# Turning the first LayerNorm's rows by DMA crossbar transfers instead of on TensorE

## The chip, the cores and the metric

The kernel runs as one program on the 8 cores of one Trainium2 chip. The time is device microseconds of the slowest core; three runs of the kernel before took 1695.48, 1695.77 and 1696.44 us, median 1695.77. A core has TensorE (PE; its weight loads are PEld), VectorE (DVE), ScalarE (ACT), GpSimd (POOL) and SyncE (SP), and 16 DMA engines. Transfers that SP issues go through the hardware queue q1, those that POOL issues through the software queue q0; both are served by the same 16 DMA engines.

## The reference

One transformer layer with the norm behind each half, on x of 4 x 8192 x 1024 (float32):

```
q, k, v = x Wq, x Wk, x Wv                      # 1024 x 1024 each
a = softmax(causal(q k^T / 32)) v Wo
x1 = layernorm(x + a)                           # no gain, no offset
H = gelu(x1 U1 V1 + b1);  out = layernorm(x1 + H U2 V2 + b2)   # ranks 256, width 4096
```

## The kernel before

Each core takes half of the query rows of one batch entry (every other block of 128 rows): 4096 rows in eight groups g = 0 to 7 of 512 rows, each group four row blocks j = 0 to 3 of 128 rows. The products Wq Wk^T / 32 (`m_sb`) and Wv Wo (`wvo`) are made once. For a group, z = M x (8 tiles, line 572) gives the left side of the scores; scores against 2g + 2 chunks of 512 keys (line 588), exponentials on ACT, TensorE transposes of the probabilities (line 604), sums over the keys with x itself (line 620), the product with `wvo` (line 693), LayerNorm, and the two low-rank products of the feed-forward half: p1 (line 724), hidden and down (lines 738, 746), and the last product (line 772).

The program is written by hand as one instruction stream for each engine, with semaphores between them. Around the change a group goes so. While TensorE runs line 693 for row blocks 0 to 3, DVE adds each block to x (line 1047), takes its statistics (lines 947 to 951), POOL turns the variance into a factor (line 385), and DVE writes the normed row block as bf16 into `x16` (line 955, `ln1_out`), counting the semaphore `x16` up by one. TensorE meanwhile makes six of the next group's eight z tiles. Then it turns the four `x16` blocks, 32 transposes of 128 x 128 with the identity `idb` into eight PSUM tiles "xt" (line 712), ACT copies these into `x1t` (line 879), TensorE makes the z tile 6, then p1 from `x1t`, then the z tile 7 and the feed-forward. In the last group there is no next group and so no z tile.

POOL, behind the factor of block 3, issues two casting loads of the keys that come two groups later, `xtb<-xt` (float32 to bf16, DRAM to DRAM, line 351) twice, 1 MB each, and `xnb<-xn` (line 354), 2 MB. It does so in groups 0 to 5; in groups 6 and 7 nothing is left to cast. In group 0 further casts, issued before, are still under way.

SP issues the loads of the scores' and values' operands from `xtb` and `xnb` into the five slots of `x_ring`, in the order in which TensorE will use them, each behind a wait for the slot's last use. In group 0 it also stores two turned chunks of x to DRAM (`xtb<-p_sb`, line 453), and behind TensorE's last "down" product it loads one chunk (`p_sb<-xtb`, line 468), which the fourth score chunk of group 1 reads.

All PSUM tiles but the accumulators share a ring of six banks in a fixed order that a table (`psum_numbers`) gives; a tile waits for the copy-out of the tile six places earlier.

Of the kernel before, what the change touches and what calls it, by code (L numbers as in the profile page):

```python
# [8 lines left out]
AF = mybir.ActivationFunctionType  # L9
# [6 lines left out]
NG = 8  # L16
RB = 6
# [24 lines left out]
def psum_numbers():  # L42

    ring, ring_out, acc, acc_out, count = {}, [], {}, [], {}

    def put(number, out, key, by):
        count[by] = count.get(by, 0) + 1
        number[key] = len(out)
        out.append((by, count[by]))  # L50

    def product(name, h, n_ring):
        for e in range(8):
            put(ring if e < n_ring else acc, ring_out if e < n_ring else acc_out, (name, h, e),
                name + ("_act" if e % 2 == 0 else "_dve"))

    def z(g, f):
        put(ring, ring_out, ("z", g, f), "z")

    def scores(g, ts):  # L60
        for t in ts:
            for j in range(4):
                put(ring, ring_out, ("s", g, t, j), "exp")

    def turned_x(g, c):
        for j in range(4):
            for h in range(2):
                put(ring, ring_out, ("xp", g, c, j, h), "xp_act" if h == 0 else "xp_dve")

    product("m", 0, RB)  # L70
    product("m", 1, RB)
    turned_x(0, 0)
    for f in range(6):
        z(0, f)
    turned_x(0, 1)
    for f in range(6, 8):
        z(0, f)
    scores(0, range(2))
    product("w", 0, 8)
    for g in range(NG):  # L80
        if g > 0:
            scores(g, range(1, 2 * g + 2))
        for c, j in turn_order(g):
            put(ring, ring_out, ("t", g, c, j), "turn_dve" if j % 2 == 0 else "turn_act")
        for e in range(8):
            put(acc, acc_out, ("av", g, e), "ot_act" if e % 2 == 0 else "ot_dve")
        if g == 0:
            product("w", 1, 8)
            turned_x(1, 0)
        for j in range(4):  # L90
            for h in range(2):
                put(ring, ring_out, ("wo", g, j, h), "x1")
        if g == 0:
            turned_x(1, 1)
        if g + 1 < NG:
            for f in range(6):
                z(g + 1, f)
        for j in range(4):
            for h in range(2):
                put(ring, ring_out, ("xt", g, j, h), "xt")  # L100
        if g + 1 < NG:
            z(g + 1, 6)
        for rc in range(2):
            put(ring, ring_out, ("p1", g, rc), "p1")
        if g + 1 < NG:
            z(g + 1, 7)
        for rc in range(2):
            put(acc, acc_out, ("q2", g, rc), "q2")
        for fc in range(32):
            put(ring, ring_out, ("h", g, fc), "gelu")  # L110
        if g + 1 < NG:
            scores(g + 1, range(1))
        for j in range(4):
            for h in range(2):
                put(ring, ring_out, ("f", g, j, h), "r2")
    return ring, ring_out, acc, acc_out
# [59 lines left out]
def build_program():  # L176
# [25 lines left out]
    with ctx:  # L202
# [36 lines left out]
        x16 = P[:, 0:4096]  # L239
# [17 lines left out]
        s_mv1, s_rs1, s_mv2, s_rs2, s_ln2 = S("mv1"), S("rs1"), S("mv2"), S("rs2"), S("ln2")  # L257
        out_of = {n: S("o_" + n) for n in (
            "m_act", "m_dve", "w_act", "w_dve", "xp_act", "xp_dve", "z", "exp", "turn_act", "turn_dve", "ot_act",
            "ot_dve", "x1", "xt", "p1", "q2", "gelu", "r2")}  # L260
        d_u1, d_v1, d_u2, d_v2 = S("d_u1"), S("d_v1"), S("d_u2"), S("d_v2")
        d_const = S("d_const")
        d_slot = [S(f"d_slot{i}") for i in range(SLOTS)]
# [1 line left out]
        d_cn = [S(f"d_cn{g}") for g in range(NG)]  # L265
        d_ms, d_ml, d_xo, d_c1 = S("d_ms"), S("d_ml"), S("d_xo"), S("d_c1")
        d_out, d_last = S("d_out"), S("d_last")
        s_const = S("const")
        cast_by = {n: S("s_" + n) for n in ("cast_act", "cast_dve")}
        d_wf8 = [S(f"d_wf8_{i}") for i in range(8)]  # L270
# [65 lines left out]
        def tile_full(eng, key):  # L336

            if key in RING:
                eng.wait_ge(s_full, RING[key] + 1)
                return ps[RING[key] % RB]  # L340
            eng.wait_ge(s_acc, ACC[key] + 1)
            return ps[RB + ACC[key] % 2]
# [61 lines left out]
        def _(s):  # L404
# [7 lines left out]
            def load_scores(g, t):  # L412
                c = score_chunks(g)[t]
                n, off = claim(("s", g, t))
                s.wait_ge(d_ct[c], 16)
                s.dma_start(out=ring[:, off:off + 4096], in_=xtb.ap()[c]
                            ).then_inc(d_slot[slot(n)], 16)
# [32 lines left out]
            def store_turned(c, src):  # L450
                s.wait_ge(out_of["xp_act"], 4 * (c + 1))
                s.wait_ge(out_of["xp_dve"], 4 * (c + 1))
                s.dma_start(out=xtb.ap()[c], in_=src).then_inc(d_ct[c], 16)
# [9 lines left out]
            load_scores(1, 2)  # L463
            for c in range(2, 4):
                store_turned(c, P[:, xt1 + (c - 2) * 4096:xt1 + (c - 1) * 4096])
            s.wait_ge(d_ct[1], 16)
            s.wait_ge(s_acc, ACC[("q2", 0, 1)] + 1)
            s.dma_start(out=P[:, c1:c1 + 4096], in_=xtb.ap()[1]).then_inc(d_c1, 16)

            def load_xo(g):  # L470
                s.wait_ge(d_out, 64 * g)
                for j in range(4):
                    s.dma_start(out=x1[:, j * 1024:(j + 1) * 1024],
                                in_=xo_d.ap()[4 * g + j]).then_inc(d_xo, 16)

            load_xo(1)
            for g in range(2, NG):
                nt = 2 * g + 2
                for t in range(nt):
                    load_scores(g, t)  # L480
                    if g == NG - 1 and t == 3:
                        s.wait_ge(d_ms, 16)
                        s.wait_ge(s_acc, ACC[("av", NG - 2, 7)] + 1)
                        s.dma_start(out=m_sb, in_=mscr.ap()[:, :]).then_inc(d_ml, 16)
                if g == 2:
                    for i in range(2):
                        s.wait_ge(d_cn[i], 16)
                s.wait_ge(d_cn[g], 16)
                nu = n_units(g)
                for u in range(nu):  # L490
                    for e in range(2):
                        load_values(g, e, u)
                for e in range(2, 8):
                    for u in range(nu):
                        load_values(g, e, u)
                load_xo(g)
            for j in range(4):
                s.wait_ge(s_ln2, 4 * (NG - 1) + j + 1)
                s.dma_start(out=out_d.ap()[4 * (NG - 1) + j],
                            in_=x1[:, j * 1024:(j + 1) * 1024]).then_inc(d_last, 16)  # L500
# [3 lines left out]
        def _(t):  # L504
            def claim(key):

                if key in RING:
                    n = RING[key]
                    if n >= RB:
                        by, val = RING_OUT[n - RB]  # L510
                        t.wait_ge(out_of[by], val)
                    return n % RB
                n = ACC[key]
                if n >= 2:
                    by, val = ACC_OUT[n - 2]
                    t.wait_ge(out_of[by], val)
                return RB + n % 2

            def emptied(key):

                by, val = RING_OUT[RING[key]] if key in RING else ACC_OUT[ACC[key]]
                t.wait_ge(out_of[by], val)
# [137 lines left out]
            for g in range(NG):  # L660
# [40 lines left out]
                if more:  # L701
                    if g + 1 == NG - 1:
                        t.wait_ge(d_ml, 16)
                    for f in range(6):
                        z_tile(g + 1, f)
                for j in range(4):
                    t.wait_ge(s_x16, 4 * g + j + 1)
                    for h in range(2):
                        b = claim(("xt", g, j, h))
                        for k in range(4):  # L710
                            c0 = j * 1024 + (h * 4 + k) * 128
                            mm = t.transpose(psb[b][:, k * 128:(k + 1) * 128],
                                             x16[:, c0:c0 + 128], idb[:, :])
                        mm.then_inc(s_full, 1)
                if more:
                    z_tile(g + 1, 6)
                if g == 0:
                    t.wait_ge(d_u1, 16 * 8)
                for j in range(4):
                    emptied(("xt", g, j, 1))  # L720
                for rc in range(2):
                    b = claim(("p1", g, rc))
                    for k in range(8):
# [55 lines left out]
        def _(sc):  # L779
# [70 lines left out]
            for g in range(NG):  # L850
# [21 lines left out]
                if more:  # L872
                    for f in range(6):
                        z_out(g + 1, f)
                for j in range(4):
                    for h in range(2):
                        tile_full(sc, ("xt", g, j, h))
                        b = psb[RING[("xt", g, j, h)] % RB]
                        sc.activation(bass.AP(P, 4096 + h * 2048 + j * 128, [[32768, 128], [512, 4], [1, 128]]),  # L879
                                      b[:, 0:512].rearrange("p (n k) -> p n k", k=128),  # L880
                                      AF.Copy).then_inc(out_of["xt"], 1)
                if more:
                    z_out(g + 1, 6)
                for rc in range(2):
# [254 lines left out]
```

## Time and profile before

| | |
|---|---|
| runs | 1695.48, 1695.77, 1696.44 us |
| profiled execution, span of the slowest core (core 2) | 1695.2 us |
| spans of the eight cores | 1687.4 to 1695.2 us |
| PE busy | 1575.7 us, 93% of the span |
| DVE, ACT, POOL busy | 674.8, 623.6, 97.5 us |
| q1 and q0, share of the 16 DMA engines | 33.5%, 19.9% |

The profiled execution's own time is its span; what lies around the span shows only as the 0.6 us by which the median of the runs is longer. Busy shares are means over the span: what a change in one stage is worth is read from the stage. Positions in the span are in us from its start.

### The profile page before, as it was taken

How to read it: one execution, taken by the hardware profiler on the slowest of the kernel's cores; microseconds unless marked ns; L12 is line 12 of the kernel's file. 1: busy time of each engine (PE TensorE's matmuls, PEld its weight loads, DVE VectorE, ACT ScalarE, POOL GpSimd, SP SyncE). 2: the span in 40 equal slices, each digit the busy share in tenths (PEclk: the TensorE clock that was granted, in tenths of full speed). 3: DMA queues.
4: the chain of work that ended last, by engine and by line, in shares of the span. 5: the costliest groups of instructions: out<-in, count | busy, mean ns of one | idle time of the engine just before them, and what ended most of it. 6: DMA issues, size and time to landing. Idle time of an engine off the chain costs nothing.

```text
span 1695.2 us, 26259 instructions; the slowest of 8 cores (1687.4 to 1695.2 us)
## 1 busy us (share of the span) xinstructions
PE 1575.7 (93%) x8505; PEld 780.7 (46%) x8672; DVE 674.8 (40%) x1394; ACT 623.6 (37%) x1255; POOL 97.5 (6%) x137
## 2 busy tenths in 40 slices
PE   7888949999999999999999999999999999999985
PEld 2444424445444544454444454444454454454432
DVE  2435244172536251650525521453520535361053
ACT  3532621742355126440264420554420264441033
POOL 0111011010100010100101000110000001000000
PEclk9999979999999999999999999999999999999988
DMA  9899973845646546516755246645246215424301
GB/s 291 261 246 154 123 182 100 100 150 177 121 100 199 171 103 95 197 46 196 177 88 199 101 148 225 78 130 182 96 144 217 99 45 204 150 100 150 124 1 50
DMA packets 72046, 242.47 MB, mean 143 GB/s; under 512 B 4960, under 2 KB 10224, under 8 KB 61296
## 3 DMA queue, kind: packets, MB, share of 16 engines
q1 hardware_dynamic: 60320, 190.86, 33.5%
q0 software_dynamic: 11600, 49.93, 19.9%
q8 instruction: 80, 1.31, 0.3%
q14 instruction: 46, 0.38, 0.1%
HBM read 252.40 MB, written 52.43 MB: 180 GB/s over the span
## 4 chain that ended last, share of the span: by engine, by line
PE 88%; DMA 4%; issue 2%; ACT 2%; DVE 2%; DVEq 1%; SPq 0%; another core or an unknown queue 0%; ACTq 0%
PE ps L620 27%; PE ps L588 26%; PE ps L746 7%; PE ps L738 6%; PE ps L693 6%; PE ps L572 6%; PE ps L604 3%; DMA p_sb<-xtb 2%; PE ps L724 2%; PE ps L772 1%; PE ps L562 1%; DMA wf<-xo 1%; ACT p_sb L879 1%; PE ps L550 1%; DMA wf<-wkt 1%
## 5 line engine op out<-in xcount | busy, mean ns | idle before, releaser
L620 PE MATMUL ps<-p_sb,x_ring 128*128 128x512 bf16 (+3 forms) x2243 | 465.8, 362 | 12.6 <-ACT p_sb L859 4.0
L588 PE MATMUL ps<-x_ring,zt 128*128 128x512 bf16 (+2 forms) x2166 | 445.7, 362 | 2.3 <-ACT zt L782 0.4
L620 PEld LDWEIGHTS ps<-p_sb,x_ring 128*128 128x128 bf16 x2304 | 217.9, 98 | 236.6 <-issue 14.5
L588 PEld LDWEIGHTS ps<-x_ring,zt 128*128 128x128 bf16 x2208 | 211.4, 98 | 228.2 <-issue 0.5
L792 ACT ACTIVATE p_sb<-ps,nm 128x512 bf16<-128x512 f32 (+3 forms) x288 | 187.3, 651 | 283.8 <-DVE nm L917 283.7
L917 DVE TENSOR_REDUCE nm<-ps 128x1 f32<-128x512 f32 (+3 forms) x288 | 184.5, 645 | 214.1 <-PE ps L588 213.1
L894 ACT ACTIVATE p_sb<-ps,b_sb 128x512 bf16<-128x512 f32 x256 | 171.6, 688 | 37.4 <-PE ps L738 36.4
L1033 DVE CAST ot<-ps 128x512 bf16<-128x512 f32 x32 | 22.1, 692 | 344.0 <-PE ps L620 344.0
L746 PE MATMUL ps<-p_sb,wf 128*128 128x512 bf16 x501 | 146.3, 379 | 10.1 <-ACT p_sb L894 9.5
L738 PE MATMUL ps<-p_sb,wf 128*128 128x512 bf16 x502 | 146.3, 379 | 1.2 <-ACT p_sb L782 0.6
L385 POOL TENSOR_TENSOR rstd<-vpe,mhalf 128x1 f32<-128x1 f32 x64 | 47.6, 744 | 1461.6 <-DVE vpe L951 1461.6
L782 ACT ACTIVATE ot<-ps 128x512 bf16<-128x512 f32 x32 | 19.1, 597 | 289.5 <-PE ps L620 289.5
L1064 DVE CAST q_sb<-ps 128x512 bf16<-128x512 f32 x16 | 10.3, 686 | 289.3 <-PE ps L746 289.3
L859 ACT ACTIVATE p_sb<-ps 128x512 bf16<-128x512 bf16 (+1 forms) x144 | 77.2, 571 | 100.6 <-PE ps L604 100.2
L693 PE MATMUL ps<-wvo,ot 128*128 128x512 bf16 x498 | 110.4, 379 | 0.9 <-issue 0.2
L782 ACT ACTIVATE zt<-ps 128x512 bf16<-128x512 f32 x64 | 38.7, 605 | 194.0 <-PE ps L572 194.0
L572 PE MATMUL ps<-x_ring,p_sb 128*128 128x512 bf16 x436 | 98.8, 379 | 3.2 <-ACT x_ring L817 1.2
L604 PE MATMUL ps<-idb,p_sb 128*128 128x128 bf16 x1056 | 73.4, 220 | 19.8 <-DVE p_sb L928 16.4
L947 DVE BATCH_NORM_STATS2 bst<-x 128x6 f32<-128x512 f32 x128 | 82.4, 685 | 6.5 <-issue 0.9
L604 PEld LDWEIGHTS ps<-idb,p_sb 128*128 128x128 bf16 x1056 | 65.4, 98 | 39.0 <-issue 24.6
L746 PEld LDWEIGHTS ps<-p_sb,wf 128*128 128x128 bf16 x512 | 50.0, 98 | 72.0 <-issue 14.5
L928 DVE TENSOR_SCALAR p_sb<-p_sb,fac 128x512 bf16<-128x512 bf16 (+3 forms) x288 | 82.8, 337 | 0.1
(74 smaller groups left out, 980.0 us busy)
## 6 DMA issues: line engine op xcount, KB each, us to landing
x_ring<-xtb SPq DMA_DIRECT2D x67, 1024.0 KB, 5.7
x_ring<-xnb SPq DMA_DIRECT2D x48, 1024.0 KB, 5.4
x<-xo SPq DMA_DIRECT2D x32, 512.0 KB, 9.1
xnb<-xn POOLq DMA_DIRECT2D x8, 2048.0 KB, 37.8
out<-x POOLq DMA_DIRECT2D x28, 512.0 KB, 7.1
xtb<-xt POOLq DMA_DIRECT2D x12, 1024.0 KB, 22.7
x_ring<-xnb SPq DMA_DIRECT2D x16, 768.0 KB, 4.6
wf<-wvt SPq DMA_DIRECT2D x8, 512.0 KB, 17.7
```

The source lines that it names most:

```text
L572: mm = t.matmul(ps[b][:, :], m_sb[:, ec * 1024 + f * 128:ec * 1024 + (f + 1) * 128], xs[:, off + ec * 512:off + (ec + 1) * 512], start=(ec ...
L588: mm = t.matmul(ps[b][:, 0:w], zt[:, ec * 512 + j * 128:ec * 512 + (j + 1) * 128], xs[:, off + ec * 512:off + ec * 512 + w], start=(ec == ...
L604: mm = t.transpose(psb[b][:, k * 128:(k + 1) * 128], P[:, p0:p0 + 128], idb[:, :])
L620: mm = t.matmul(ps[b][:, q0:512], ring[:, off + k * step:off + k * step + 128], P[:, p0 + q0:p0 + 512], start=(c == 0 and k == 0), stop=(c ...
L693: mm = t.matmul(ps[b][:, :], ot[:, e * 512 + j * 128:e * 512 + (j + 1) * 128], wvo[:, e * 1024 + h * 512:e * 1024 + (h + 1) * 512], start= ...
L738: mm = t.matmul(ps[b][:, :], v1_sb[:, rc * 4096 + fc * 128:rc * 4096 + (fc + 1) * 128], p1_sb[:, rc * 512:(rc + 1) * 512], start=(rc == 0) ...
L746: mm = t.matmul(ps[b][:, :], u2_sb[:, fc * 256 + rc * 128:fc * 256 + (rc + 1) * 128], h_sb[:, (fc % 8) * 512:(fc % 8 + 1) * 512], start=(f ...
L792: sc.activation(blocks(c, j, w // 128), b[:, 0:w].rearrange("p (n k) -> p n k", k=128), AF.Exp, bias=nm[:, k:k + 1], scale=1.0, accum_out= ...
L894: sc.activation(h_sb[:, (fc % 8) * 512:(fc % 8 + 1) * 512], b[:, :], AF.Gelu_apprx_tanh, bias=b1_sb[:, fc:fc + 1]).then_inc(out_of["gelu"], 1)
L917: v.tensor_reduce(nm[:, k:k + 1], src[:, 0:width(g, c, j)], AX.X, ALU.max, negate=True).then_inc(s_nm, 1)
L928: v.tensor_scalar(pv, pv, fac[:, j * 16 + ti:j * 16 + ti + 1], None, ALU.mult).then_inc(s_scaled, 1)
L947: v.bn_stats(bst[:, j * 12 + h * 6:j * 12 + (h + 1) * 6], half(j, h))
```

## The change

The eight PSUM tiles "xt" of each group go out of the ring, with TensorE's 32 transposes and ACT's eight copies. SP issues four DMA transposes for each group instead, one for each row block, behind a wait for that block's count of `x16`; each has a semaphore of its own, and TensorE's p1 waits for all four. Nothing else is changed; the z tile 6 now follows the first six at once.

```diff
-                for j in range(4):
-                    t.wait_ge(s_x16, 4 * g + j + 1)
-                    for h in range(2):
-                        b = claim(("xt", g, j, h))
-                        for k in range(4):
-                            c0 = j * 1024 + (h * 4 + k) * 128
-                            mm = t.transpose(psb[b][:, k * 128:(k + 1) * 128],
-                                             x16[:, c0:c0 + 128], idb[:, :])
-                        mm.then_inc(s_full, 1)
...
                 for j in range(4):
-                    emptied(("xt", g, j, 1))
+                    t.wait_ge(d_x1t[j], 16 * (g + 1))
...
+            def turn_x1(g):
+
+                for j in range(4):
+                    s.wait_ge(s_x16, 4 * g + j + 1)
+                    s.dma_start_transpose(
+                        out=bass.AP(P, 4096 + j * 128, [[32768, 128], [512, 8], [1, 128]]),
+                        in_=x16[:, j * 1024:(j + 1) * 1024]).then_inc(d_x1t[j], 16)
...
             for g in range(2, NG):
                 nt = 2 * g + 2
                 for t in range(nt):
                     load_scores(g, t)
+                    if t == 4:
+                        turn_x1(g - 1)
...
                 load_xo(g)
+            turn_x1(NG - 1)
```

On SP, at the end of group 0 and in group 1. Before (`p_sb<-xtb` is the one chunk load, `x<-xo` the residual rows, `x_ring<-xtb` the scores' operands of group 2):

```order
37 L453 DMA xtb<-p_sb 128x4096 [waits o_xp_act,o_xp_dve] x2
38 L468 DMA p_sb<-xtb 128x4096 [waits d_ct1,acc]
39 L473 DMA x<-xo 128x1024 [waits d_out]
40 L473 DMA x<-xo 128x1024 x3
41 L416 DMA x_ring<-xtb 128x4096 [waits full,d_ct4]
42 L416 DMA x_ring<-xtb 128x4096 [waits acc,d_ct5]
43 L416 DMA x_ring<-xtb 128x4096 [waits acc,d_ct0]
44 L416 DMA x_ring<-xtb 128x4096 [waits acc,d_ct1]
45 L416 DMA x_ring<-xtb 128x4096 [waits acc,d_ct2]
46 L416 DMA x_ring<-xtb 128x4096 [waits full,d_ct3]
```

And now:

```order
37 L451 DMA xtb<-p_sb 128x4096 [waits o_xp_act,o_xp_dve] x2
38 L466 DMA_TRANSPOSE p_sb<-p_sb 128x8x128 [waits x16] x4
39 L471 DMA p_sb<-xtb 128x4096 [waits d_ct1,acc]
40 L476 DMA x<-xo 128x1024 [waits d_out]
41 L476 DMA x<-xo 128x1024 x3
42 L414 DMA x_ring<-xtb 128x4096 [waits full,d_ct4]
43 L414 DMA x_ring<-xtb 128x4096 [waits acc,d_ct5]
44 L414 DMA x_ring<-xtb 128x4096 [waits acc,d_ct0]
45 L414 DMA x_ring<-xtb 128x4096 [waits acc,d_ct1]
46 L414 DMA x_ring<-xtb 128x4096 [waits acc,d_ct2]
47 L483 DMA_TRANSPOSE p_sb<-p_sb 128x8x128 [waits x16] x4
48 L414 DMA x_ring<-xtb 128x4096 [waits full,d_ct3]
```

In group 0 the four transposes stand directly behind the two stores of turned chunks; in groups 1 to 6 they stand behind the fifth load of the next group's scores.

On PE, group 1 from the last line-693 products on (`zt` tiles are line 572, p1 is `u_sb`). Before:

```order
260 L693 MATMUL ps<-wvo,ot 128x512 x64
261 L572 MATMUL ps<-x_ring,p_sb 128x512 x48
262 L712 MATMUL ps<-idb,p_sb 128x128 x32
263 L572 MATMUL ps<-x_ring,p_sb 128x512 x8
264 L724 MATMUL ps<-p_sb,u_sb 128x512 x16
265 L572 MATMUL ps<-x_ring,p_sb 128x512 x8
```

And now, at the same place (lines shifted by the edit):

```order
258 L707 MATMUL ps<-wvo,ot 128x512 x64
259 L586 MATMUL ps<-x_ring,p_sb 128x512 x56
260 L729 MATMUL ps<-p_sb,u_sb 128x512 x16
261 L586 MATMUL ps<-x_ring,p_sb 128x512 x8
```

Seven z tiles (56 products) now run in one piece, and p1 follows them without the 32 transposes between.

## Rows read from the trace of the kernel before

**Rows 1.** The page: span, and the chain of waits by engine.
```profile
span 1695.2 us, 26259 instructions; the slowest of 8 cores (1687.4 to 1695.2 us)
...
PE 88%; DMA 4%; issue 2%; ACT 2%; DVE 2%; DVEq 1%; SPq 0%; another core or an unknown queue 0%; ACTq 0%
```
**Rows 2.** Timeline, PE, group 4: start, length, line, operation, count, idle before.
```profile
827.83 10.52 PE L572 MATMUL ps<-x_ring,p_sb 128*128 128x512 bf16 x47
838.19 2.36 PE L712 MATMUL ps<-idb,p_sb 128*128 128x128 bf16 x32
840.66 1.89 PE L572 MATMUL ps<-x_ring,p_sb 128*128 128x512 bf16 x7
843.22 3.61 PE L724 MATMUL ps<-p_sb,u_sb 128*128 128x512 bf16 x16 [0.67 <-ACT p_sb L879]
```
**Rows 3.** Timeline, DVE, group 4: row blocks 1, 2 and 3 normed into `x16`.
```profile
827.77 0.81 DVE L955 TENSOR_SCALAR p_sb<-x,mv,rstd 128x1024 bf16<-128x1024 f32 x1
...
831.75 0.82 DVE L955 TENSOR_SCALAR p_sb<-x,mv,rstd 128x1024 bf16<-128x1024 f32 x1
833.07 0.81 DVE L955 TENSOR_SCALAR p_sb<-x,mv,rstd 128x1024 bf16<-128x1024 f32 x1 [0.51 <-POOL rstd L385]
```
**Rows 4.** Timeline, POOL, group 4: the issues of the casts.
```profile
832.92 1.79 POOL L351 DMA_DIRECT2D xtb<-xt  x2
834.70 0.74 POOL L354 DMA_DIRECT2D xnb<-xn  x1
```
**Rows 5.** DMA issues from 834 to 836: KB, us from issue to landing.
```profile
xnb<-xn POOLq DMA_DIRECT2D x1, 2048.0 KB, 36.7
```
**Rows 6.** DMA from 836 to 871: packets; queue, packets, MB, share of 16 engines.
```profile
DMA packets 173, 4.10 MB, mean 117 GB/s; under 512 B 47, under 2 KB 47, under 8 KB 47
...
q0 software_dynamic: 171, 4.06, 93.0%
```
**Rows 7.** Timeline, SP, group 0: the second store of a turned chunk.
```profile
146.05 0.32 SPq L453 DMA_DIRECT2D xtb<-p_sb  x1
```
**Rows 8.** DMA issues from 145 to 148.
```profile
xnb<-xn POOLq DMA_DIRECT2D x1, 2048.0 KB, 91.0
xtb<-p_sb SPq DMA_DIRECT2D x1, 1024.0 KB, 45.3
```
**Rows 9.** DMA queues from 160 to 190.
```profile
q0 software_dynamic: 116, 3.05, 94.1%
q1 hardware_dynamic: 90, 0.67, 5.5%
```
**Rows 10.** Timeline, PE, group 0: p1.
```profile
163.62 3.61 PE L724 MATMUL ps<-p_sb,u_sb 128*128 128x512 bf16 x16
```
**Rows 11.** Timeline, PE: group 1's fourth score chunk, behind its load.
```profile
236.78 10.02 PE L588 MATMUL ps<-p_sb,zt 128*128 128x512 bf16 x31 [18.28 <-DMA p_sb<-xtb]
```
**Rows 12.** DMA issues from 196 to 199.
```profile
p_sb<-xtb SPq DMA_DIRECT2D x1, 1024.0 KB, 38.5
```
**Rows 13.** DMA from 1685 to 1695 (40 slices of 0.25 us).
```profile
DMA  0000000000000004999999999999999999994000
...
q1 hardware_dynamic: 576, 2.10, 52.8%
```
**Rows 14.** Timeline, SP: the last outputs.
```profile
1688.09 2.93 SPq L499 DMA_DIRECT2D out<-x  x4
```
**Rows 15.** DMA queues from 7.9 to 11.6.
```profile
q0 software_dynamic: 211, 0.06, 17.3%
```
**Rows 16.** Timeline, DVE, group 7: row block 3 normed.
```profile
1634.34 0.81 DVE L955 TENSOR_SCALAR p_sb<-x,mv,rstd 128x1024 bf16<-128x1024 f32 x1 [0.51 <-POOL rstd L385]
```
**Rows 17.** Timeline, PE, group 7: p1.
```profile
1637.42 1.86 PE L724 MATMUL ps<-p_sb,u_sb 128*128 128x512 bf16 x4 [1.00 <-ACT p_sb L879]
1639.51 3.90 PE L724 MATMUL ps<-p_sb,u_sb 128*128 128x512 bf16 x11 [0.22 <-issue]
```
**Rows 18.** Busy time from 237 to 245: engines, PEclk, DMA share, GB/s.
```profile
237.00:245.00 8.00, 7.95 (x24) 3.02 (x24) 1.70 (x4) 1.72 (x6) 0.00 (x0) 0.64 0.30 88
```

More of the change, by code:

```diff
@@ L97, in psum_numbers @@
                 z(g + 1, f)
-        for j in range(4):
-            for h in range(2):
-                put(ring, ring_out, ("xt", g, j, h), "xt")
         if g + 1 < NG:
@@ L259, in build_program @@
             "m_act", "m_dve", "w_act", "w_dve", "xp_act", "xp_dve", "z", "exp", "turn_act", "turn_dve", "ot_act",
-            "ot_dve", "x1", "xt", "p1", "q2", "gelu", "r2")}
+            "ot_dve", "x1", "p1", "q2", "gelu", "r2")}
         d_u1, d_v1, d_u2, d_v2 = S("d_u1"), S("d_v1"), S("d_u2"), S("d_v2")
@@ L267, in build_program @@
         d_out, d_last = S("d_out"), S("d_last")
+        d_x1t = [S(f"d_x1t{j}") for j in range(4)]
         s_const = S("const")
@@ L465, in _ @@
                 store_turned(c, P[:, xt1 + (c - 2) * 4096:xt1 + (c - 1) * 4096])
+            for j in range(4):
+                s.wait_ge(s_x16, j + 1)
+                s.dma_start_transpose(
+                    out=bass.AP(P, 4096 + j * 128, [[32768, 128], [512, 8], [1, 128]]),
+                    in_=x16[:, j * 1024:(j + 1) * 1024]).then_inc(d_x1t[j], 16)
             s.wait_ge(d_ct[1], 16)
@@ L474, in load_xo @@
                                 in_=xo_d.ap()[4 * g + j]).then_inc(d_xo, 16)
+            def turn_x1(g):
+                for j in range(4):
+                    s.wait_ge(s_x16, 4 * g + j + 1)
+                    s.dma_start_transpose(
+                        out=bass.AP(P, 4096 + j * 128, [[32768, 128], [512, 8], [1, 128]]),
+                        in_=x16[:, j * 1024:(j + 1) * 1024]).then_inc(d_x1t[j], 16)
             load_xo(1)
@@ L705, in _ @@
                         z_tile(g + 1, f)
-                for j in range(4):
-                    t.wait_ge(s_x16, 4 * g + j + 1)
-                    for h in range(2):
-                        b = claim(("xt", g, j, h))
-                        for k in range(4):
-                            c0 = j * 1024 + (h * 4 + k) * 128
-                            mm = t.transpose(psb[b][:, k * 128:(k + 1) * 128],
-                                             x16[:, c0:c0 + 128], idb[:, :])
-                        mm.then_inc(s_full, 1)
                 if more:
@@ L874, in _ @@
                         z_out(g + 1, f)
[L875 to L881, printed above, removed]
                 if more:
```

## The prediction

> **What bounds the kernel now.** I read the page first: TensorE carries 88% of the chain that ends last [rows 1], so what counts is when TensorE is let on. Then the stage itself, in group 4, which stands for groups 1 to 6. TensorE makes six z tiles, then the 32 transposes from 838.19 on, the z tile 6, a wait of 0.67 us for ACT's copy, and p1 at 843.22 [rows 2]. Six z tiles, 48 products, take 838.19 - 827.83 = 10.36 us, so one of 8 products 1.73 us. Without transposes and copies p1 could start at 838.19 + 1.73 = 839.92, so 3.3 us earlier: that is all a group can win.
>
> Next, when the data is there. DVE ends row block 1 at 828.58, block 2 at 832.57 and block 3 at 833.88 [rows 3]; block 0, by the same step of 4 us, at 824.6. So the last transfer has 6.0 us to land unnoticed, and from 9.3 us on (843.22 - 833.88) the group loses. That alone looks roomy.
>
> Last, what else the DMA engines do in those microseconds, the view that decides. POOL issues its casts at 832.92 and 834.70 [rows 4], 36.7 us to the landing of the last, at 871.4 [rows 5]. From 836 to 871 q0 holds the engines for 93% of the time, with 171 - 47 = 124 large packets of 4.06 MB, so 33 KB each [rows 6]. Over 16 engines these are 7.75 each in 35 us: one large packet every 4.5 us. DMA looks idle in most slices of such a stretch only because a packet is counted where it starts.
>
> What a q1 transfer does beside such packets is seen in group 0. The second store of a turned chunk is issued at 146.05 [rows 7], with q0 full of casts that land at 145.77 + 91.0 = 236.8. It takes 45.3 us [rows 8]: 1 MB in rows of 8 KB, 8 rows on each engine and one semaphore write, 9 turns of 5.0 us. From 160 to 190 q0 starts 93 large packets (3.05 MB at 33 KB) and q1 82 of 8 KB [rows 9]: the engine takes one packet of q1, then one of q0, whatever their sizes. The chunk load behind it takes 38.5 us in the same traffic [rows 12]. So what counts for a crossbar transfer is how many packets each engine has of it when the casts run.
>
> **The change part by part.** *Removed.* 32 transposes and a z tile's wait on TensorE, 3.3 us in each of groups 1 to 6. ACT's eight copies lie beside TensorE's work and are worth nothing of their own. In group 7 the same steps stand open.
>
> *Added: four DMAs a group on SP.* SP is not held up: behind them stands the sixth score load, which waits for scores made after p1 anyway. From issue to first packet it is some 0.8 us (issue 1688.09, first bytes in the slice from 1688.75 [rows 13, 14]).
>
> *A piece with the engines free.* The trace of before has no crossbar transfer, so bounds. A packet of q1 is one contiguous run there: 8 KB for a row of 4096 bf16, 4 KB for a row of 1024 float32. A piece is 256 KB, 16 KB for each engine. From below: 4 packets of 4 KB at 0.165 us (52.8% of 16 x 10 us over 512 of them [rows 13]), 0.7 us. From above: each packet of 256 B costs what one of 4 KB does, 64 x 0.165 = 10.6 us. The destination's runs are 128 bf16 elements, 256 B, and the nearest row is q0's 211 packets of some 280 B at 17.3% of 16 x 3.7 us, 0.049 us each [rows 15]: 64 packets, 3.1 us. I take that. The Trainium skill ("Advanced Engine Details and Errata", section X-Bar Transpose (TRN2)) says that such transfers are as fast as regular ones, with 350 to 400 GB/s expected; by that a piece of 256 KB is an estimated 0.7 us, my lower bound, and the change would win its 3.3 us a group if nothing else used the engines. The trace agrees on what ordinary transfers reach, but it shows that speed is not the question here: one packet in 4.5 us is.
>
> *Groups 1 to 5.* Piece 2: issued at 832.7, first packet 833.5, done at 836.6 by 3.1 us, but from 835.8 on the casts run, so some 16 packets and the semaphore write stay. Piece 3 comes whole behind it, 65 packets. The casts have 8 large packets on each engine, so 8 turns carry 8 packets and the rest, 74 x 0.049 = 3.6 us, waits until 871.4: p1 at 875.0 instead of 843.22. With input rows of 2 KB as packets (8 and a semaphore write) the casts' end would decide as well, without the 3.6. TensorE then stands still for 35 us; behind the wait of 18.28 us before, 31 products took 10.02 us instead of 31 x 0.216 = 6.7 [rows 11], with the granted clock at 0.64 over the next 8 us [rows 18], between its levels of 1.2 and 2.4 GHz: 3.3 us. So 28.2 + 3.6 + 3.3 = 35.1 us a group, 176 for five.
>
> *Group 0.* The four pieces stand in q1 behind the store that lands at 146.05 + 45.3 = 191.4, and get some 10 turns until 236.8; the remaining 250 packets of 260 take 12.3 us, so p1 at 249.1 instead of 163.62 [rows 10]. Against this stands a cover: before, TensorE waited 18.28 us for the chunk load, from 218.5 to 236.78 [rows 11]. From p1 to 218.5 it is 54.9 us of work, and the chunk load, behind the casts now, is hidden in it. So the fourth chunk starts at 249.1 + 54.9 = 304.0, 67 us late (the slow clock is paid once in both).
>
> *Group 6* has no casts: piece 3 runs behind piece 2 and is done 3.1 x 2 + 0.9 us behind block 2, just when the z tile 6 ends: the whole 3.3 us are won. *Group 7*: block 3 is there at 1635.15 [rows 16], block 2 at 1633.83 by the same step; two pieces from 1634.8 end at 1641.0, p1 at 1641.3 instead of 1637.42 [rows 17], and all 16 of its products at the low clock, 1.1 us more: 5 us lost.
>
> Sum: 176 + 67 - 3 + 5 = 245 us. Against the profiled execution's 1695.2 that is 1940; the median of the runs stands 0.6 us above that execution, which is nothing here.
>
> **The rivals.** *Few large packets.* If a piece is 4 packets of 4 KB on each engine and its semaphore write, piece 2 gets through before the casts and piece 3 needs 5 turns: 835.8 + 5 x 4.5 = 858.3, 15.1 + 3.3 = 18.4 us a group, 92 for five; group 0 has 20 turns, still past 236.8, +56; group 7 +2, group 6 -3: 1842. With one packet and one write, piece 3 lands at 844.8 (+2 a group), and group 0's 8 turns end at 229, +47: 1750. For it: bundles of 33 KB exist in q0. Against it: no row of q1 shows a packet larger than a run.
>
> *The crossbar itself is the bound.* At the upper price, 10.6 us a piece and 42 a group: in groups 1 to 5 at 871.4 187 packets are left, 31 us, p1 at 902: 59 + 3 each, 311; group 0 41 us behind the casts, +96; group 6 p1 at 825.5 + 42.4 in group 4's times, +28; group 7 +33: 2163. For it: nothing in the trace shows 256 B packets sustained over a whole piece. The Trainium skill ("VectorE: DVE Perf Modes", section The three transpose paths) puts a crossbar transpose of 128 x 128 at 1309 ns against 390 on TensorE; eight of these in a row would be an estimated 10.5 us a piece, this case. No run here shows it.
>
 Then every group from 1 to 6 wins 3.3 us, 20 in all, for as long as the last piece lands within 6 us; in group 0 p1 comes earlier or, behind the store, at about 192, from a gain eaten by the chunk load to a loss of 10; group 7 loses 3: 1678 to 1688, say 1682. For it: turn-taking is seen for packets of 8 KB alone, none of 256 B stood beside a large one. Against it: semaphore writes of 4 B seem to cost turns too: at the 5.2 us between large packets that 93 in 30 us make, 8 turns are 41 us and 9 are 46, and the store took 45.3.
>
> **How the numbers follow.** Casts' end decides, 1940: 0.52, with 1905 (2 KB packets) to 1990 as its own range. Few large packets: 0.28 (1842 for 0.2, 1750 for 0.08). Crossbar the bound, 2163: 0.09. Faster, 1682: 0.11. The range of 1735 to 2000 leaves out the faster case and the slow crossbar, 2 in 10. A measurement here tells 0.2% (3.4 us) from no change; faster keeps 0.11, 0.03 falls within that bound from between the faster and the one-packet case, and slower has 0.86.
>
> **What would show it.** In the profile after: p1's wait for a DMA, some 30 us in groups 1 to 5, ending a few us behind the landing of `xnb<-xn`; none in group 6; in group 0 p1 near 249 and no wait for the chunk load. The packets of the transposes, their size and number, tell the cases apart, and so does their time to landing: some 4 us in group 6, 40 in groups 1 to 5. I am wrong if the transposes land within 9 us of block 3 in groups 1 to 5, or if p1 of group 0 starts before 191.

## The result and the profile after

The changed kernel takes 1934.36 us (four runs, 1929.13 to 1940.01) against 1696.11 us for the kernel before on the same chip: a ratio of 1.139, interval 1.135 to 1.143. The forecast was 1940. The ratio, like every time and ratio below, goes by fast runs alone (here 1929.13 and 1937.63), without those in which one die is granted a clearly lower clock or which lie well above the kernel's fastest; of two kernels, named below, the profile is of another run, and only waits for a DMA are read in it.

The page of the slowest core, with the group of line 729 (p1, which was line 724):

```profile
span 1926.5 us, 25754 instructions; the slowest of 8 cores (1847.4 to 1926.5 us)
...
DMA packets 105834, 250.81 MB, mean 130 GB/s; under 512 B 38752, under 2 KB 44016, under 8 KB 95088
...
PE 74%; DMA 13%; SPq 5%; DVE 3%; issue 2%; DVEq 1%; ACT 1%; POOL 0%; ACTq 0%; POOLq 0%
...
L729 PE MATMUL ps<-p_sb,u_sb 128*128 128x512 bf16 x128 | 43.6, 516 | 269.3 <-DMA p_sb<-p_sb 269.3
```

In the chain PE falls from 88% to 74% and DMA rises from 4% to 13% [rows 1]. One group of instructions, p1, stands still for 269.3 us, and every microsecond of it is put down to the transposes (`p_sb<-p_sb`). That is more than the 231 us by which the span grew, because at the same time the 32 transposes of each group, the wait for ACT's copies and the wait for the chunk load [rows 11] went away.

TensorE on core 0: p1 of group 0, then the z tiles and p1 of groups 4, 6 and 7 (start, length, line, operation, count, idle before):

```profile
248.69 5.15 PE L729 MATMUL ps<-p_sb,u_sb 128*128 128x512 bf16 x16 [85.88 <-DMA p_sb<-p_sb]
...
995.88 12.25 PE L586 MATMUL ps<-x_ring,p_sb 128*128 128x512 bf16 x56
1042.78 5.75 PE L729 MATMUL ps<-p_sb,u_sb 128*128 128x512 bf16 x16 [34.65 <-DMA p_sb<-p_sb]
...
1578.13 3.62 PE L729 MATMUL ps<-p_sb,u_sb 128*128 128x512 bf16 x16
...
1869.34 5.49 PE L729 MATMUL ps<-p_sb,u_sb 128*128 128x512 bf16 x16 [9.64 <-DMA p_sb<-p_sb]
```

The second and third row answer [rows 2]: the transposes are gone and seven z tiles run in one piece, but p1 starts 34.65 us behind them. Group 6, with no casts, has no wait; group 7 has 9.64 us. Behind a stall p1 itself takes 5.1 to 6.5 us in groups 0 to 5, where it took 3.61 [rows 2, 10]; the granted clock over group 4's p1 is 0.61, between its levels of 1.2 and 2.4 GHz.

The same stage on DVE and POOL, core 0 (answering [rows 3, 4]):

```profile
1000.96 1.78 POOL L349 DMA_DIRECT2D xtb<-xt  x2
1001.12 0.81 DVE L953 TENSOR_SCALAR p_sb<-x,mv,rstd 128x1024 bf16<-128x1024 f32 x1 [0.51 <-POOL rstd L383]
1002.74 0.74 POOL L352 DMA_DIRECT2D xnb<-xn  x1
```

And its DMA on core 0: q1 from 994 to 996, both queues from 1004 to 1039, q1 from 1040 to 1043, and the issues of 1002 to 1004 (queue, packets, MB, share of 16 engines; KB, us to landing):

```profile
q1 hardware_dynamic: 1015, 0.25, 66.0%
...
q0 software_dynamic: 160, 4.19, 103.1%
q1 hardware_dynamic: 144, 0.03, 0.7%
...
q1 hardware_dynamic: 944, 0.23, 44.9%
...
xnb<-xn POOLq DMA_DIRECT2D x1, 2048.0 KB, 38.9
p_sb<-p_sb SPq DMA_TRANSPOSE x1, 40.5
```

From 994 to 996 one piece passes with the engines free: 0.25 MB in 1015 packets, 250 B each, at 66.0% of 32 engine-us, so 21 ns a packet and 1.3 us of transfer for the piece. From 1004 to 1039 q0 moves 4.19 MB, 127 packets at 33 KB and some semaphore writes, and q1 gets 144 small ones through: about one for one, as in [rows 9]. The other 944 leave in the first 3 us behind the casts. The last casting load, issued at 1002.74, lands 38.9 us later, at about 1041.6; p1 starts at 1042.78. That is the forecast's picture of a group; its sizes are taken up below.

What the forecast did not have is that the cores differ. Spans, and the wait of p1 on three cores (us in total, times, longest):

```profile
core 0: 1926.5 us, clock 0.921
core 1: 1922.2 us, clock 0.919
core 2: 1874.1 us, clock 0.930
core 3: 1847.4 us, clock 0.939
...
core 7: 1921.7 us, clock 0.921
```
```profile
PE ps L729 <- DMA p_sb<-p_sb: 269.3, 7, 85.9
...
PE ps L729 <- DMA p_sb<-p_sb: 209.0, 7, 104.3
...
PE ps L729 <- DMA p_sb<-p_sb: 266.6, 7, 163.0
```

The rows of waits are those of cores 0, 2 and 7. Core 0 loses 86 us in group 0 and 33 to 36 in each of groups 1 to 5; core 2 104 and 19; core 7 163 and 19. Before, the spans lay within 8 us of each other; now they spread over 79.

### The profile page after: what moved, and what is told of

Read it like the earlier page. It is cut to its first block, busy times and chain, and to the rows that moved or that the text cites. A ratio compares the mean times of both kernels' runs of the same rounds, so it can differ in the third digit from the quotient of the medians.

```text
span 1926.5 us, 25754 instructions; the slowest of 8 cores (1847.4 to 1926.5 us)
## 1 busy us (share of the span) xinstructions
PE 1573.5 (82%) x8416; PEld 766.9 (40%) x8416; DVE 674.6 (35%) x1394; ACT 591.6 (31%) x1191; POOL 97.1 (5%) x137
## 3 DMA queue, kind: packets, MB, share of 16 engines
q0 software_dynamic: 11600, 49.93, 17.6%
## 4 chain that ended last, share of the span: by engine, by line
PE 74%; DMA 13%; SPq 5%; DVE 3%; issue 2%; DVEq 1%; ACT 1%; POOL 0%; ACTq 0%; POOLq 0%
PE ps L634 24%; PE ps L602 23%; DMA p_sb<-p_sb 11%; PE ps L751 6%; PE ps L743 6%; PE ps L707 6%; SPq L466 5%; PE ps L618 3%; PE ps L729 2%; PE ps L586 2%; PE ps L777 1%; PE ps L576 1%; DMA wf<-xo 1%; PE ps L564 1%; DMA wf<-wkt 1%
## 5 line engine op out<-in xcount | busy, mean ns | idle before, releaser
L634 PE MATMUL ps<-p_sb,x_ring 128*128 128x512 bf16 (+2 forms) x2304 | 469.2, 362 | 8.7 <-DVE p_sb L933 4.7
L602 PE MATMUL ps<-x_ring,zt 128*128 128x512 bf16 (+3 forms) x2208 | 448.2, 363 | 0.4 <-ACT zt L787 0.4
L634 PEld LDWEIGHTS ps<-p_sb,x_ring 128*128 128x128 bf16 x2304 | 217.4, 98 | 235.5 <-issue 12.4
L729 PE MATMUL ps<-p_sb,u_sb 128*128 128x512 bf16 x128 | 43.6, 516 | 269.3 <-DMA p_sb<-p_sb 269.3
L751 PE MATMUL ps<-p_sb,wf 128*128 128x512 bf16 x512 | 148.4, 379 | 9.8 <-ACT p_sb L892 9.8
L743 PE MATMUL ps<-p_sb,wf 128*128 128x512 bf16 x512 | 148.5, 379 | 0.6 <-ACT p_sb L787 0.6
L729 PEld LDWEIGHTS ps<-p_sb,u_sb 128*128 128x128 bf16 x128 | 15.5, 125 | 297.2 <-issue 292.2
L787 ACT ACTIVATE p_sb<-ps 128x512 bf16<-128x512 f32 x24 | 14.0, 595 | 336.9 <-PE ps L729 330.2
## 6 DMA issues: line engine op xcount, KB each, us to landing
xtb<-xt POOLq DMA_DIRECT2D x12, 1024.0 KB, 23.1
```

Source lines behind the costliest of these rows:

```text
L602: mm = t.matmul(ps[b][:, 0:w], zt[:, ec * 512 + j * 128:ec * 512 + (j + 1) * 128], xs[:, off + ec * 512:off + ec * 512 + w], start=(ec == ...
L634: mm = t.matmul(ps[b][:, q0:512], ring[:, off + k * step:off + k * step + 128], P[:, p0 + q0:p0 + 512], start=(c == 0 and k == 0), stop=(c ...
L729: mm = t.matmul(ps[b][:, :], u1_sb[:, k * 256 + rc * 128:k * 256 + (rc + 1) * 128], x1t[:, k * 512:(k + 1) * 512], start=(k == 0), stop=(k ...
L743: mm = t.matmul(ps[b][:, :], v1_sb[:, rc * 4096 + fc * 128:rc * 4096 + (fc + 1) * 128], p1_sb[:, rc * 512:(rc + 1) * 512], start=(rc == 0) ...
L751: mm = t.matmul(ps[b][:, :], u2_sb[:, fc * 256 + rc * 128:fc * 256 + (rc + 1) * 128], h_sb[:, (fc % 8) * 512:(fc % 8 + 1) * 512], start=(f ...
```

## The experiments

**Group 0 left on TensorE, groups 1 to 7 by crossbar.**

```
+BY_DMA = [1, 2, 3, 4, 5, 6, 7]
...
+                if g not in BY_DMA:
...
```

Behind the condition stand the 32 transposes and the eight copies of before; SP's four transfers of group 0 go.

> Group 0 turns its rows on TensorE with ACT's copies as before; groups 1 to 7 by crossbar transfers. Turn-taking theory (each DMA engine passes one 256-byte packet of the crossbar queue for one 33 KB packet of POOL's casts): group 0 costs nothing, and with no stall there the cores stay in step, so all cast at the same time and a cast packet takes 4.4 us everywhere; groups 1 to 5 lose 28 to 35 us each, 6 and 7 about 0: 1845 to 1875 us, cores within 15 us of each other. Rival, the crossbar or SP's issue is slow by itself: groups 6 and 7, which have no casts beside them, would stall as long as 1 to 5. Rival, the cores' spread (1847 to 1926) comes from the casts of groups 1 to 5: the spread would stay at some 70 us here.

Measured: 1845.24 and 1859.25 us, ratio 1.092 (1.086 to 1.098). The cores' spans lie between 1822 and 1844. On core 3, the slowest:

```profile
PE ps L742 <- DMA p_sb<-p_sb: 164.8, 6, 33.5
PE ps L602 <- DMA p_sb<-xtb: 17.8, 1, 17.8
```

In groups 1 to 5 p1 waits some 155 us on the slowest core (164.8 less the 9.65 of group 7; 29 to 34 us each), and the wait for the chunk load, 18.28 us in [rows 11], is back as it was. Time and waits are close to what turns alone gave. The spread of 79 us falls to 21, where 15 was expected: most of it comes from group 0.

**Only group 0 by crossbar.** The same edit with `BY_DMA = [0]`.

> Group 0 alone by crossbar transfers, groups 1 to 7 on TensorE as before. Turn-taking alone: p1 of group 0 starts when group 0's casts have landed, 237 to 250 on every core, some 67 us late at the end: 1755 to 1775 us, cores within 15 us. 
Measured: 1773.96 us, by time within the forecast of turns alone, but with the cores' ends 24 us apart instead of within 15. The profiled execution, of 1801.22 us, has the wait of p1 of group 0 from 63.4 to 119.4 us by core; those of cores 5 and 3:

```profile
PE ps L746 <- DMA p_sb<-p_sb: 63.4, 1, 63.4
...
PE ps L746 <- DMA p_sb<-p_sb: 119.4, 1, 119.4
```

The cores differ in this wait by 56 us, and p1 starts between 238 and 281, which turns alone do not give; but the spans end only 38 us apart, short of the 50 that the coupled case expected. Neither forecast is met whole, and by itself this run doesn't decide; the next one says more.

**Plain copies in the same runs.** The transposes become ordinary transfers of the same 256 B runs, so the rows are not turned.

```
-                s.dma_start_transpose(
+                s.dma_start(
...
-                        in_=x16[:, j * 1024:(j + 1) * 1024]).then_inc(d_x1t[j], 16)
+                        in_=x16[:, j * 1024:(j + 1) * 1024].rearrange("p (n k) -> p n k", k=128)).then_inc(d_x1t[j], 16)
```

> The crossbar transfers replaced by plain copies of the same 256-byte runs, in the same place of the same queue (the rows are not turned, so the numbers that follow are other ones). Turn-taking alone: as the crossbar, 1900 to 1945 us, the same spread of the cores and stalls in group 0 of 70 to 160 us. Coupling theory: groups 1 to 5 stall as with the crossbar (19 us where a core casts alone, up to 35 where all cast together), but group 0 ends with the casts, p1 at 230 to 250 on every core, no packet of 256 bytes that takes 2.4 us, cores within 20 us of each other: 1885 to 1935 us. Rival, the crossbar itself is what is slow: copies land in a few us and the time is near 1680.

Measured: 1917.85 and 1913.70 us, ratio 1.129 (1.126 to 1.132), so nearly all of the loss remains without any crossbar. Groups 1 to 5 wait 23 to 38 us, group 7 9.4. But group 0 is now alike on all cores, 72.5 to 76.3 us. The cores still end 42 us apart, where 20 was expected: the waits of groups 1 to 5 drift apart by core (on core 4 from 31.8 down to 23.1 us). Core 7 in group 0, on PE and SP, first of the changed kernel and then of this one:

```profile
147.97 174.22 SPq L466 DMA_TRANSPOSE p_sb<-p_sb  x4
324.49 5.89 PE L729 MATMUL ps<-p_sb,u_sb 128*128 128x512 bf16 x16 [162.95 <-DMA p_sb<-p_sb]
```
```profile
147.17 85.75 SPq L466 DMA_DIRECT2D p_sb<-p_sb  x4
236.02 5.84 PE L729 MATMUL ps<-p_sb,u_sb 128*128 128x512 bf16 x16 [74.60 <-DMA p_sb<-p_sb]
```

And the queues there, of the changed kernel from 250 to 320 and of this one from 190 to 226, while its casts run:

```profile
q1 hardware_dynamic: 684, 0.17, 136.3%
q0 software_dynamic: 49, 0.96, 9.2%
```
```profile
q0 software_dynamic: 162, 3.90, 96.7%
q1 hardware_dynamic: 162, 0.04, 0.8%
```

Plain packets of 256 B beside the casts take 0.8% of 16 x 36 us over 162, 28 ns each, about one for one with the large ones, and the casts hold the engines for 96.7%. The crossbar's take 136.3% of 16 x 70 us over 684, 2.2 us each on the mean, and meanwhile the casts move 0.96 MB in 70 us instead of 3.90 in 36: at 33 KB that is 29 large packets, one every 2.4 us for the whole core, where beside the plain copies 119 in 36 us make one every 0.3 us. By the start and length of each packet in the trace one large packet is under way for 54 of these 70 us and two for 14. So here the casts run on little more than one engine at a time, and many of the small packets on the others last as long as a large one. Core 0 of the changed kernel, from 225 to 242, shows the same for a shorter time, seven large packets in 17 us:

```profile
q1 hardware_dynamic: 598, 0.15, 124.6%
q0 software_dynamic: 20, 0.23, 7.1%
```

Crossbar packets beside casts do not suffice for it: in group 4, from 1004 to 1039 above, they went through one for one, at 0.7% of 16 x 35 us over 144, 27 ns each.
**Casts behind the transposes, all groups.** POOL waits for the four pieces before it issues a group's casts.

```
                 if gi + 2 < NG:
+                    for j in range(4):
+                        g.wait_ge(d_x1t[j], 16 * (gi + 1))
+                if gi + 2 < NG:
                     cast_xt(2 * gi + 4)
                     cast_xt(2 * gi + 5)
+                    if gi == 0:
+                        cast_xn(0)
+                        cast_xn(1)
                     cast_xn(gi + 2)
```

The casts of `xn` for groups 0 and 1, issued ahead of group 0 before, so come behind that wait as well.

> All eight groups by crossbar transfers; POOL waits for the four transfers of a group before it issues that group's casts, and the two casts that group 0 found under way (2 MB each) are issued behind its transfers too. Turn-taking theory: with no cast beside them a piece lands in 3.1 us, groups 1 to 6 win 3.3 us each, group 0 wins up to 3 and loses it at the chunk load, group 7 loses 1.5: 1672 to 1690 us. Rival, crossbar or SP's queue slow by itself: the casts change nothing, 1900 to 1940. Rival, casts that start 5 us later come too late for the group after next: waits for xtb or xnb in groups 2 to 7, over 1700.

Measured: 1682.20 and 1686.08 us, ratio 0.993 (0.990 to 0.995): from 14% slower to 0.7% faster with the same transposes, as turns alone expected. Core 4 of the profiled execution, of 1716.70 us, in two rows of its waits:

```profile
PE ps L605 <- DMA p_sb<-xtb: 27.0, 1, 27.0
...
PE ps L732 <- DMA p_sb<-p_sb: 9.7, 1, 9.7
```

p1 waits in group 7 alone. Group 0 gives back: the casts stand later, and the chunk load among them costs 27.0 us instead of 18.28 [rows 11].

**Casts behind, groups 1 to 6 alone by crossbar.** `BY_DMA = [1, 2, 3, 4, 5, 6]` with the same wait on POOL; groups 0 and 7 as before, the first casts in their old place.

> Groups 1 to 6 by crossbar transfers with their casts issued behind them, groups 0 and 7 on TensorE with casts as before. Turn-taking theory: no DMA wait at p1 in groups 1 to 6, 3.3 us won in each and nothing given back at the chunk load: 1674 to 1680 us, faster than the kernel before by 0.9 to 1.3% and faster than with group 0 by crossbar. Rival, the gain of 3.3 us a group is not all there because something behind p1 comes late: 1685 or more.

Measured: 1674.97, 1675.66 and 1677.22 us, ratio 0.987 (0.985 to 0.989). Its largest wait for DMA, and PE in group 4, core 4:

```profile
PE ps L604 <- DMA p_sb<-xtb: 18.9, 1, 18.9
```
```profile
817.96 12.25 PE L588 MATMUL ps<-x_ring,p_sb 128*128 128x512 bf16 x56
830.05 3.62 PE L744 MATMUL ps<-p_sb,u_sb 128*128 128x512 bf16 x16
```

p1 follows 12.09 us behind the first z tile; before, 843.22 - 827.83 = 15.39 [rows 2]. That is the 3.3 us a group of the forecast, and six of them are 20 of the 22 us won. The 18.9 us for the chunk load are left.

**The casts of `xn` for groups 0 and 1 late**, behind group 0's outputs: on top of the last kernel, and on the kernel before.

```
-            cast_xn(0)
-            cast_xn(1)
 ...
                 if gi < NG - 1:
 ...
+                if gi == 0:
+                    cast_xn(0)
+                    cast_xn(1)
```

> As the run before it, and the two casts of 2 MB that POOL issues ahead of group 0 are issued behind group 0's outputs instead. Turn-taking theory: the chunk load of group 1 then stands beside 4 MB less of casts and lands before it is used, so TensorE's wait of 18 us goes: 1656 to 1664 us. Rival, the loads of the residual rows for group 1, which now run beside these casts with 32 rows an engine, come late: p1 of group 1 waits and the gain is eaten, 1675 to 1700.

> The kernel before with those two casts behind group 0's outputs and nothing else: 1676 to 1682 us if the chunk load's wait goes, near 1696 if the residual rows' loads take its place. No crossbar transfer in it.

Measured: 1673.94 to 1674.55 us, ratio 0.986 (0.985 to 0.988), and on the kernel before 1692.2, ratio 0.997 (0.996 to 0.998). The forecast for the first missed by 10 us and the rival came; on the kernel before, too, the time is nearer to the rival's. A wait on core 7 of the first:

```profile
PE ps L709 <- DVE x L1068: 10.0, 1, 10.0
```

The chunk load is no longer waited for, but DVE now waits 18.7 us for the residual rows (`x<-xo`), whose loads fall among the two casts, and TensorE 10 us for DVE. On the kernel before DVE's wait is 17.6 us (core 6).

**The two casts apart**: the one for group 0 behind group 0's own casts, the one for group 1 at the head of group 1's. First on top of the crossbar kernel, then on the kernel before.

```
-            cast_xn(0)
-            cast_xn(1)
 ...
+                if gi == 1:
+                    cast_xn(1)
                 if gi + 2 < NG:
 ...
                     cast_xn(gi + 2)
+                if gi == 0:
+                    cast_xn(0)
```

> Groups 1 to 6 by crossbar transfers with casts behind them; of the two casts that stood ahead of group 0, one goes behind group 0's other casts and one stands first of group 1's. Turn-taking theory: 6 MB of casts in group 0 run from 148 to about 202, the chunk load issued near 198 takes few turns and lands before 219, the residual rows stand beside no cast: both waits go, 1655 to 1662 us. Rival, the loads for group 2 (issued near 345, beside 6 MB of casts from 300 to 354) come late instead: 1670 or more.

> The kernel before, its 32 transposes a group on TensorE as they were; only the cast of xn for group 0 is issued behind group 0's three casts, and that for group 1 ahead of group 1's. Theory: what the best version gained over the one with casts behind in groups 1 to 6, some 15 us, is the wait for the chunk load alone and has nothing to do with the crossbar, so this kernel loses the same wait of 18.3 us and runs in 1679 to 1685 us, a ratio of 0.989 to 0.993. Rival: the move pays only together with the crossbar, since here nothing keeps group 1's cast behind the transposes; it then meets the next residual load as the move of both casts did, and the time is 1689 to 1696 us.

Measured: 1661.11 to 1661.43 us, ratio 0.979 (0.976 to 0.981), and 1680.25 and 1680.53 us on the kernel before, whose own runs there had the median 1696.4. Both came as expected. The page of the first:

```profile
span 1659.6 us, 25942 instructions; the slowest of 8 cores (1651.6 to 1659.6 us)
...
PE 90%; DVE 3%; DMA 2%; issue 2%; ACT 1%; DVEq 1%; SPq 0%; ACTq 0%
```

DMA is down from 4% of the chain [rows 1] to 2%. The two gains add up: 16 us for the chunk load, which has nothing to do with the transposes, and 1680.4 - 1661.2 = 19 us for the crossbar in groups 1 to 6, against 6 x 3.3 = 20. This version beats both kernels.

## Why the prediction was right

**Groups 1 to 5: right in kind, 163 against 176.** p1 of core 0 came later by 31.7, 34.5, 33.9, 33.0 and 30.3 us in these groups. Of the three parts, the casts' end held: one small packet for each large one, and in group 4 the last cast landed 38.9 us behind its issue where 36.7 was taken [rows 5]. The drain behind it was mis-sized: a packet was priced at 0.049 us from the nearest row [rows 15] and takes 0.021 to 0.023 (66.0% of 32 engine-us over 1015, 44.9% of 48 over 944), so the 59 left on each engine took 1.3 us instead of 3.6. The low clock costs p1 1.5 to 2.8 us, not 3.3. A piece lands 3.0 us after its issue with the engines free, where the forecast had 0.8 + 3.1, and only 1.3 of it is transfer. The price also holds only where cores cast together. Core 2, group 4, its p1, and its queues from 978 to 996:

```profile
1000.80 5.40 PE L729 MATMUL ps<-p_sb,u_sb 128*128 128x512 bf16 x14 [18.77 <-DMA p_sb<-p_sb]
```
```profile
q0 software_dynamic: 144, 3.67, 95.9%
q1 hardware_dynamic: 143, 0.03, 1.3%
```

Turns are again one for one, but 3.67 MB pass in 18 us, so a large packet takes 16 x 18 x 0.959 / 111 = 2.5 us instead of 4.5, and the wait is 18.77 us. Cores 0 and 1, whose p1 of group 0 starts at 248.7 and 245.1, wait 32 to 36 us in each of groups 1 to 5; cores 2 to 7, whose starts group 0 has spread from 231 to 324, wait 18 to 28. That the casts of other cores at the same time are the cause is argued from this, not tried.

**Group 0: the size right by errors that cancel.** Forecast was p1 at 249.1 and a net loss of 67; core 0 shows 248.69 and about 69.3 (the first z tile of the next group at 356.37 instead of 287.03), and the fourth score chunk runs without its wait, as the cover said. But on core 0 the last cast, issued at 148.72, landed 96.0 us later, at 244.7 and not at 236.8, and the drain behind it took 4.0 us instead of 12.3: two errors of some 8 us, one against the other. And p1 lies between 230.8 and 324.5 on the eight cores. The step took the four pieces to share turns with the casts and nothing more; plain copies do that (231.7 to 237.9, 235.5 on core 0), crossbar transfers also held the casts back, on core 0 from 225 to 242. Core 7 lost 77 us more in group 0 and got them back at 19 instead of 35 us a group in groups 1 to 5: it ended 5 us ahead of core 0. To that extent it is luck that the total came within 0.3%. "SP is not held up" failed here too: SP was held for 97 us over the four pieces on core 0 and stands with 5% in the chain; the chunk load behind them was not late by it, since it waits for the down product until 284.66.

**Groups 6 and 7.** Group 6 won the whole 3.3 us: p1 follows its first z tile by 1578.13 - 1566.04 = 12.09 us instead of 15.39. From p1 to p1 only 1.3 of it shows, since p1 of group 5 itself ran 2.2 us longer at the low clock. In group 7 p1 starts 1.6 us later, not 5: the pieces are quicker than priced, p1's 9.64 us of waiting replace the 32 transposes and their copies, and its products were no slower than before (5.49 us against 6.35 on core 0).

**The rivals.** *Few large packets*: the page counts 33792 more packets under 512 B than before, 32 pieces x (1024 + 32), so the crossbar moves runs of 256 B, not rows. *The crossbar itself the bound*, at 10.6 us a piece: 1.3 us of transfer. The Trainium skill ("VectorE: DVE Perf Modes", The three transpose paths) gives 1309 ns for 128 x 128; by the row from 994 to 996 that is about what eight such blocks take together, so the time of one block can't be added up eightfold. *Faster*: it needed more than one small packet for a large one; 144 against 127, or 160 with the semaphore writes, says no. It is what the kernel becomes once no cast runs beside the transposes.

The transposes land in 3.1 us against 2.9 for a plain copy of the same runs (medians of the 28 transfers of groups 1 to 7, core 0):

```profile
L483 SPq DMA_TRANSPOSE p_sb<-p_sb x28: 1232/1239/2390, 353.2 to 1866.0; - x28
...
DMA to landing us min/median/max: 3.0/3.1/41.8
```
```profile
L483 SPq DMA_DIRECT2D p_sb<-p_sb x28: 593/594/606, 341.0 to 1848.1; - x28
...
DMA to landing us min/median/max: 2.8/2.9/41.4
```

The Trainium skill's sentence that such transfers are as fast as regular ones ("Advanced Engine Details and Errata", X-Bar Transpose (TRN2)) agrees with these medians. The 350 to 400 GB/s that the prediction takes from the same section are not reached here: 0.25 MB in 1.3 us of transfer are some 190 GB/s. The maxima, 41.8 and 41.4, say why it didn't help.

## What to carry to other kernels

Before moving work to DMA, count the packets of the transfer on each engine and look at the packet size of whatever else runs then: in these runs a transfer with more packets on an engine than the other had left ended only behind the other, however few bytes it had. If it stands on the critical path, put the other transfer behind it (here one wait on POOL turned 14% slower into 0.7% faster), and then follow what the delayed transfer meets next, since a load made late can cost as much as the wait that was cured. A transfer that nothing needs soon (here the first two casts of `xn`) can be worth moving by itself: it won 16 us in the place where it met nothing, some 5 us where it met the residual rows.

## What the runs showed of the hardware that was not expected

- In group 0 crossbar packets of 256 B last 2.2 us each beside casts (core 7), and the casts fall to 0.96 MB in 70 us; plain copies of the same runs there take 28 ns a packet beside casts of 3.90 MB in 36 us. In group 4 (core 0) crossbar packets beside casts take 27 ns.
- The large cast packet takes 2.5 us in group 4 of core 2, 4.5 us in that of core 0, while core 1 casts at the same time (its p1 starts 3.2 us earlier); the cause was not tried.
- Issuing a crossbar transfer holds SP for 1.24 us, a plain copy of the same runs for 0.59; with the queue behind casts SP was held over four of them for 97 us (core 0) and 174 us (core 7), and for 86 us over four plain copies (core 7). The 97 us are the 5% of SP in the chain.
